# A shared network's inner width of 352 worked in pieces of 128, 128 and 96 instead of four times 88

## What was changed

The inner width is cut into three pieces, of 128, 128 and 96. Tiles that had 88 partitions have 128, and each instruction on a piece covers only the partitions of its own width. Since three is odd, the buffer of a piece is chosen by its running number instead of its number within the quarter. The host lays the down weights out in 384 rows of which the last 32 are zeros; they are loaded but not read.

```diff
--- before.py
+++ after.py
@@ -37,6 +37,7 @@
 HK, HD2 = 16, 8
 E, M, TOPK, GROUPS, TOPG, CAP = 64, 176, 6, 8, 3, 96
 MS = 352
+MS_PARTS = [(0, 128), (128, 128), (256, 96)]
 ROW = D + E
 SUMS = 2
 
@@ -1340,7 +1341,7 @@
         self.zeros = m.sb("p5_zeros", [P, D])
         self.gw = m.sb("p5_gw", [P, KT, E])
         self.sgu = m.sb("p5_sgu", [P, KT, 2, MS])
-        self.sd = m.sb("p5_sd", [M // 2, 2 * MS // M, D])
+        self.sd = m.sb("p5_sd", [P, len(MS_PARTS), D])
 
 
 def long_conv(nc, carry, ctxR, kpad, dcol, x1_dram, x1T_dram, kz_dram, gwT, sguT, sdT, rows_dram, sums_dram):
@@ -1486,8 +1487,7 @@
 
     free = iter(spent + spent_later)
     NT = TOK // P
-    MH = M // 2
-    SM = MS // MH
+    SM = len(MS_PARTS)
     MAIN, TAIL = M - P // 2, P // 2
     WROW = KT * 2 * M + D
     NPRE, NW, XPRE, NX, NY = 4, 16, 8, 12, 6
@@ -1542,15 +1542,15 @@
             one_hi = m.sb("p5_one_hi", [P, HT, HI, E])
             diag, summed, spread = (res[:].rearrange("p a n -> p (a n)")[:, lo:hi] for lo, hi in ((0, 768), (768, 816), (816, 1200)))
             found, found_i = m.sb("p5_found", [CAP, E]), m.sb("p5_missing", [CAP, E])
-            sg = [m.sb(f"p5_sg{i}", [MH, 512]) for i in range(2)]
-            gx = [m.sb(f"p5_gx{i}", [MH, 512]) for i in range(2)]
-            ux = [m.sb(f"p5_ux{i}", [MH, 512]) for i in range(2)]
-            hs = [m.sb(f"p5_hs{i}", [MH, SM, 512]) for i in range(2)]
+            sg = [m.sb(f"p5_sg{i}", [P, 512]) for i in range(2)]
+            gx = [m.sb(f"p5_gx{i}", [P, 512]) for i in range(2)]
+            ux = [m.sb(f"p5_ux{i}", [P, 512]) for i in range(2)]
+            hs = [m.sb(f"p5_hs{i}", [P, SM, 512]) for i in range(2)]
             rstats = [m.sb(f"p5_xstats{i}", [P, 4, 6]) for i in range(2)]
             rm, rr, rt, shift = ([m.sb(f"p5_x{n}{i}", [P, 4]) for i in range(2)] for n in ("mean", "rstd", "tmp", "shift"))
             ps_r = m.ps("p5_ps_r", [P, NT, E])
             ps_gu = [m.ps(f"p5_ps_gu{i}", [P, 512]) for i in range(4)]
-            ps_g, ps_u = [ps_gu[i][0:MH, :] for i in range(2)], [ps_gu[i + 2][0:MH, :] for i in range(2)]
+            ps_g, ps_u = ps_gu[0:2], ps_gu[2:4]
             ps_d = [m.ps(f"p5_ps_d{i}", [P, 512]) for i in range(2)]
             ps_c = ps_d[1][:, 0:E]
             flat_r = ps_r[:].rearrange("p t e -> p (t e)")
@@ -1608,14 +1608,15 @@
 
                 for n in range(LATE * SM):
                     q, s, i = n // SM, n % SM, n % 2
+                    part = slice(0, MS_PARTS[s][1])
                     pool.wait_ge(sig_done, n + 1)
                     pool.wait_ge(gx_done, n + 1)
-                    nc.gpsimd.tensor_tensor(out=gx[i][:], in0=gx[i][:], in1=sg[i][:], op=ALU.mult).then_inc(silu_done, 1)
+                    nc.gpsimd.tensor_tensor(out=gx[i][part, :], in0=gx[i][part, :], in1=sg[i][part, :], op=ALU.mult).then_inc(silu_done, 1)
                     pool.wait_ge(silu_done, n + 1)
                     pool.wait_ge(ux_done, n + 1)
                     if q >= 2:
                         pool.wait_ge(down_mm, (q - 1) * 4)
-                    nc.gpsimd.tensor_tensor(out=hs[q % 2][:, s, :], in0=gx[i][:], in1=ux[i][:], op=ALU.mult).then_inc(h_done, 1)
+                    nc.gpsimd.tensor_tensor(out=hs[q % 2][part, s, :], in0=gx[i][part, :], in1=ux[i][part, :], op=ALU.mult).then_inc(h_done, 1)
 
                 pool.wait_ge(rows_out, DMA)
                 pool.wait_ge(index_made, 1)
@@ -1655,9 +1656,10 @@
                     if n >= 2:
                         pe.wait_ge(gx_done, n - 1)
                         pe.wait_ge(ux_done, n - 1)
+                    lo, width = MS_PARTS[s]
                     for half, ps in ((0, ps_g), (1, ps_u)):
                         for k in range(KT):
-                            last = nc.tensor.matmul(ps[i], sgu[:, k, half, s * MH:(s + 1) * MH],
+                            last = nc.tensor.matmul(ps[i][0:width, :], sgu[:, k, half, lo:lo + width],
                                                     xT[:, k, q * 512:(q + 1) * 512], start=(k == 0), stop=(k == KT - 1))
                     last.then_inc(up_mm, 1)
 
@@ -1682,8 +1684,8 @@
                     for t in range(4):
                         if q * 4 + t >= 2:
                             pe.wait_ge(down_cp, q * 4 + t - 1)
-                        for s in range(SM):
-                            last = nc.tensor.matmul(ps_d[t % 2][:, 0:D], hs[q % 2][:, s, t * P:(t + 1) * P], sd[:, s, :],
+                        for s, (lo, width) in enumerate(MS_PARTS):
+                            last = nc.tensor.matmul(ps_d[t % 2][:, 0:D], hs[q % 2][0:width, s, t * P:(t + 1) * P], sd[0:width, s, :],
                                                     start=(s == 0), stop=(s == SM - 1))
                         last.then_inc(down_mm, 1)
 
@@ -1749,15 +1751,16 @@
 
                 def keep_up(q):
                     for s in range(SM):
-                        n, i = q * SM + s, s % 2
+                        n = q * SM + s
+                        i, part = n % 2, slice(0, MS_PARTS[s][1])
                         act.wait_ge(up_mm, n + 1)
                         if n >= 2:
                             act.wait_ge(h_done, min(n - 1, LATE * SM))
                         if n - 1 > LATE * SM:
                             act.wait_ge(h_late, n - 1 - LATE * SM)
-                        nc.scalar.activation(sg[i][:], ps_g[i], ACT.Sigmoid).then_inc(sig_done, 1)
-                        nc.scalar.copy(gx[i][:], ps_g[i]).then_inc(gx_done, 1)
-                        nc.scalar.copy(ux[i][:], ps_u[i]).then_inc(ux_done, 1)
+                        nc.scalar.activation(sg[i][part, :], ps_g[i][part, :], ACT.Sigmoid).then_inc(sig_done, 1)
+                        nc.scalar.copy(gx[i][part, :], ps_g[i][part, :]).then_inc(gx_done, 1)
+                        nc.scalar.copy(ux[i][part, :], ps_u[i][part, :]).then_inc(ux_done, 1)
 
                 def keep_down(q):
                     for t in range(4):
@@ -1900,14 +1903,15 @@
                 nc.vector.tensor_copy(index[:], found_i[:]).then_inc(index_made, 1)
 
                 for s in range(SM):
-                    n, i = LATE * SM + s, s % 2
+                    n = LATE * SM + s
+                    i, part = n % 2, slice(0, MS_PARTS[s][1])
                     dve.wait_ge(sig_done, n + 1)
                     dve.wait_ge(gx_done, n + 1)
-                    tt(out=gx[i][:], in0=gx[i][:], in1=sg[i][:], op=ALU.mult).then_inc(silu_late, 1)
+                    tt(out=gx[i][part, :], in0=gx[i][part, :], in1=sg[i][part, :], op=ALU.mult).then_inc(silu_late, 1)
                     dve.wait_ge(silu_late, s + 1)
                     dve.wait_ge(ux_done, n + 1)
                     dve.wait_ge(down_mm, (LATE - 1) * 4)
-                    tt(out=hs[LATE % 2][:, s, :], in0=gx[i][:], in1=ux[i][:], op=ALU.mult).then_inc(h_late, 1)
+                    tt(out=hs[LATE % 2][part, s, :], in0=gx[i][part, :], in1=ux[i][part, :], op=ALU.mult).then_inc(h_late, 1)
                 then(tt(out=over[:], in0=sel[:], in1=over[:], op=ALU.subtract))
                 tt(out=over[:], in0=over[:], in1=score, op=ALU.mult).then_inc(over_made, 1)
                 for q in range(4):
@@ -2224,7 +2228,9 @@
     wgu = np.concatenate([wgu, np.concatenate([wd[:, 0:main, :], np.zeros((E, P - main, D), np.float32)], 1)], 2)
     wd = wd[:, main:M, :]
     sgu = np.stack([f["Sg"], f["Su"]]).reshape(2, MS, KT, P).transpose(3, 2, 0, 1)
-    sd = f["Sd"].reshape(D, MS // (M // 2), M // 2).transpose(2, 1, 0)
+    sd = np.zeros((len(MS_PARTS) * P, D), np.float32)
+    sd[0:MS] = f["Sd"].T
+    sd = sd.reshape(len(MS_PARTS), P, D).transpose(1, 0, 2)
     return dict(
         gwT=c(f["gate_weight"].T), sguT=c(sgu), sdT=c(sd), wguT=c(wgu), wdT=c(wd),
         ctxR=c(ctx), kpad=kpad, dcol=c(np.asarray(i["L0_xattn_D"])[:, None]),
```

## The program it belongs to

```python
B, S, H = hidden_states.shape          # 16, 128, 256
E, M = (64, 176); MS = 352             # Sg, Su: (352, 256), Sd: (256, 352)
x = hidden_states.reshape(-1, H)
logits = x.astype(jnp.float32) @ gate_weight.astype(jnp.float32).T
scores = jax.nn.softmax(logits, axis=-1)
...
y = jnp.sum(yk * topk_w[..., None].astype(yk.dtype), axis=1)
shared = jax.nn.silu(x @ Sg.T) * (x @ Su.T) @ Sd.T
return (y + shared).reshape(B, S, H)
```

## Where the time went without the edit

| | before |
|---|---|
| median of 3 runs | 2683.45 us (2679.98 to 2697.99) |
| the profiled execution | 2684.88 us, span 2683.3 us |
| TensorE matmul (PE) busy | 2089.9 us, 78% |
| VectorE (DVE) busy | 1782.0 us, 66% |
| ScalarE (ACT) busy | 1171.2 us, 44% |
| GpSimd (POOL) busy | 949.7 us, 35% |

### Profiler output for the unedited kernel

One profiled execution on the slowest core, in us unless ns is written; L12 is line 12 of the kernel. 1 busy time (PEld: TensorE's weight loads), 2 busy tenths in 40 slices (PEclk: granted clock), 3 DMA queues, 4 the chain that ended last, 5 costly groups with the idle time before them and its releaser, 6 DMA issues. The chain is left out here.

```text
span 2683.3 us, 39123 instructions
## 1 busy us (share of the span) xinstructions
PE 2089.9 (78%) x11986; PEld 1431.6 (53%) x11986; DVE 1782.0 (66%) x4393; ACT 1171.2 (44%) x2701; POOL 949.7 (35%) x994
## 2 busy tenths in 40 slices
PE   7999999998366676666666665564999959898994
PEld 4555555554354555554555543453888723466673
DVE  4777777776567777777778786664655538663343
ACT  2555555555355555555545543452333200423332
POOL 1444444443322222222222222210544435434773
PEclk7999999999688888778777787787999979898896
DMA  2656665666246778898999999963422140209984
GB/s 84 124 117 122 122 121 116 123 123 122 80 125 171 195 201 233 207 245 240 264 268 280 297 295 270 275 173 108 121 86 86 55 168 20 73 15 274 233 202 115
DMA packets 633791, 439.18 MB, mean 164 GB/s; under 512 B 290736, under 2 KB 586544, under 8 KB 628360
## 3 DMA queue, kind: packets, MB, share of 16 engines
q1 hardware_dynamic: 520664, 267.21, 38.8%
q0 software_dynamic: 42016, 130.60, 18.9%
q10 hardware_dynamic: 70931, 39.23, 5.0%
HBM read 236.63 MB, written 191.84 MB: 160 GB/s over the span
## 5 line engine op out<-in xcount | busy, mean ns | idle before, releaser
L934 ACT ACTIVATE p_diag_o<-p_ident,p_gd 128x128 f32<-128x128 f32 x1152 | 360.7, 389 | 316.2 <-PE p_ps_o L890 313.6
L386 DVE SCALAR_TENSOR_TENSOR p_y<-p_ps_proj,p_w,p_y 128x508 f32<-128x508 f32 (+2 forms) x576 | 416.1, 741 | 117.9 <-ACT p_y L300 104.2
L890 PE MATMUL p_ps_o<-p_ws,p_diag_o 128*128 128x128 f32 x1792 | 335.6, 349 | 166.5 <-ACT p_diag_o L934 85.1
L890 PEld LDWEIGHTS p_ps_o<-p_ws,p_diag_o 128*128 128x128 f32 x1792 | 295.2, 249 | 235.4 <-DVE p_ws L626 86.1
L236 PE MATMUL p_ps_proj<-p_x,p_w 128*128 128x512 f32 x768 | 342.7, 596 | 2.7 <-ACT p_beta_t L291 2.7
L849 PE MATMUL p_ps_z<-p_turned,p_gcol 112*32 112x128 f32 x3584 | 150.5, 302 | 230.4 <-DMA p_turned<-history 229.7
L200 POOL TENSOR_TENSOR p_kq<-p_y,p_sig 128x512 f32<-128x512 f32 x128 | 162.3, 1271 | 380.4 <-ACT p_sig L311 379.7
L849 PEld LDWEIGHTS p_ps_z<-p_turned,p_gcol 112*32 112x32 f32 x3584 | 96.9, 119 | 291.5 <-DMA p_turned<-history 256.0
L576 DVE SCALAR_TENSOR_TENSOR p_zo<-p_ws,p_gd,p_zo 128x128 f32<-128x128 f32 x768 | 239.7, 347 | 3.4
L570 DVE TENSOR_TENSOR p_ws<-p_ws,p_dec 128x128 f32<-128x128 f32 (+2 forms) x192 | 119.1, 620 | 174.1 <-PE p_ps_o L890 173.9
L236 PEld LDWEIGHTS p_ps_proj<-p_x,p_w 128*128 128x128 f32 x768 | 141.9, 191 | 158.0 <-issue 154.7
(11 more groups left out here) (251 smaller groups left out, 3905.9 us busy)
## 6 DMA issues: line engine op xcount, KB each, us to landing
history<-p_hist SPq DMA_DIRECT2D x18, 2048.0 KB, 13.1
gram<-p_gram SPq DMA_DIRECT2D x64, 512.0 KB
p_w<-in_wguT SPq DMA_DIRECT2D x64, 480.0 KB
history_sums<-p_sums ACTq DMA_DIRECT2D x112, 256.0 KB, 5.1
p_zo<-history_sums POOLq DMA_DIRECT2D x28, 1024.0 KB, 11.7
decays<-p_dec SPq DMA_DIRECT2D x64, 256.0 KB, 2.3
beta_v<-p_bv SPq DMA_DIRECT2D x64, 256.0 KB, 2.5
p_dec<-decays POOLq DMA_DIRECT2D x32, 512.0 KB, 7.4
```

Source lines behind the costliest of these rows:

```text
L386: nc.vector.scalar_tensor_tensor(out=yv[:, :, s:], in0=pv[:, :, 0:T - s], scalar=par[j % 2][:, kind, TAPS - 1 - s:TAPS - s], in1=yv[:, :, ...
L890: nc.tensor.matmul(ps_o[s // 4 % 2][:, s % 4, :], diag_o[p // DO % NDO][:, p % DO, :], rows[:, r, :], start=(s % 4 == 0 and r == 0), stop= ...
L934: last = nc.scalar.activation(diag_o[n % NDO][:, p % DO, :], ident[:], ACT.Copy, scale=gd[g][:, r, s:s + 1])
```

## A guess before measuring

TensorE was taken to bound the kernel where the change acts. A gain of 8.5 us by the second table's end plus 6.9 us behind it made 15 us, less perhaps 1 us: 2669 us, range 2660 to 2682 us.

## On the chip

New time over old: 0.9956, so close to no change.

| | before | after |
|---|---|---|
| median of 20 runs each | 2683.72 us (2663.24 to 2700.02) | 2671.7 us (2653.31 to 2683.16) |
| ratio of times | | 0.9956, 95% interval 0.9936 to 0.9976 |
| span of the profiled execution | 2683.3 us | 2680.2 us |
| TensorE matmul busy, instructions | 2089.9 us, 11986 | 2068.9 us, 11922 |

The kernel became 12 us faster, with the interval from 6 to 17 us. The two profiled executions differ by only 3.1 us, and that is no contradiction. In the one after, the first up matmul starts at 2320.24 us instead of 2311.12, 9.1 us later, behind some 2300 us of work that the change leaves as it is but for a load of down weights 33 KB larger; in the eight traces of this study this start lies between 2302.97 and 2321.05 us.

A forecast was written before the change was run, and what follows sets the result against it.

The forecast's parts named there:

- about 21 us go from TensorE: Shared network's up and down products: each falls from 128 instructions to 96, taking 13.8 + 7.0 us off TensorE, not all reaching the end.
- a pass of another engine stays as long: Elementwise passes of the shared network: 16 pieces become 12, each as long as before, since a piece keeps 512 columns.
- the first two quarters gain about 5 us: First two up products end 6.9 us sooner, but following matmuls need VectorE's scan, ending at 2336.7: about 5 us gained.
- the middle, from down(0) to the second table: TensorE's work, 5.2 us shorter, finishes before VectorE's first one-hot tables, so VectorE sets the pace, with perhaps 3 us to gain.
- VectorE's second set of comparisons: VectorE's routing: 11.11 us against 2.77 us beside GpSimd's multiplies; perhaps 3 us to gain, but it then waits for the first table matmul.
- nothing is lost at the second table: End of the second run of one-hot matmuls: the gain there was put at 8.5 us.
- the last three pieces of up and two down products give 6.9 us in full: Behind the second table: 3.4 + 3.5 = 6.9 us less, all on the path, since TensorE alone leads there.
- the last store may take 1 us back: End of the shared network: the last store may give back 1 us of the 15 us gained.
- The way to no gain, a lower clock in the expert stage: Expert stage: granted clock lower by 0.06 over some 215 us of TensorE work costs 16 us, giving 2685 us; no separate chance.

## Looking back

### Why the prediction was right, and where a term was off

The stretch of the shared network runs from the first up matmul to the first transpose of the expert stage. The prediction said 2669 us, by 15 us less in the stretch of the shared network and 1 us at most given back; measured were 2671.7 us, 12.0 us less by the medians, and 13.2 us less in that stretch by the two traces, from 117.7 to 104.5 us. Down(0) is again the down product of the first quarter of tokens, and the first and the second table are the two runs of 64 matmuls over VectorE's one-hot masks.

The main cause: TensorE led this stretch and has 64 instructions less in it, 32 of the up product at 0.43 us and 32 of the down product at 0.22 us, since an instruction takes as long for 88 columns or rows as for 128. With just those instructions put back, on the same tiles and with the elementwise passes still at three pieces, the kernel took 2681.67 us against 2680.34 us before, a ratio of 0.9997 (0.9967 to 1.0028), and the stretch grew from 104.5 to 116.2 us. With three pieces of 88, which leaves 88 of the 352 inner columns out, the stretch was 104.4 us: it is the number of pieces that costs, and not their width.

The Trainium skill, TensorE: Matmul & The Clock Gate, Step-by-step: what each phase is for, says that a matmul's throughput goes by the columns that stream past the weights. By that rule a piece costs the same at any width, and the traces agree: 0.43 us for 512 streamed columns at 88 and at 128 columns of weights. The page's rate of one column a cycle would give some 0.21 us at 2.4 GHz, an estimate; for these float32 instructions the measured 0.43 us holds. The section LDWEIGHTS of the same page has the load grow with the columns of the weights; the traces agree in the sense of it, 161 ns at 88 and 190 ns at 128, and the load lies beside the matmuls.

Point by point:

- That about 21 us go from TensorE and not all of it reaches the end, because VectorE's routing runs beside, was right. So was that a pass of another engine stays as long: ScalarE's sigmoid takes 592 ns at 88 partitions and 597 at 128. After the change TensorE waits 1.18 and 2.30 us for VectorE ahead of the rank matmuls, 1.35 us ahead of the first table and 2.26 us ahead of the second, together 7.1 us; before, the only one of these waits was 0.56 us, ahead of the second table.
- That the first two quarters gain about 5 us was too much as a price for the change. The traces show 34.97 us before and 30.48 after up to the first down product, but 1.6 us of it is clock: in the trace before, from which the prediction was worked out, the granted clock stood at 0.72 over the first 6 us of the up matmuls. That the 5 us look nearly met in this pair of traces is luck. With all of TensorE's work put back and an even clock, this part took 33.37 us, so fewer instructions bring 2.9 us. Another 0.6 us is VectorE's scan, for which the rank matmuls wait: it ended 26.15 us behind the first up matmul instead of 25.56, where the prediction held it fixed.
- That the middle, from down(0) to the second table, gains 3.5 us more, paced by VectorE's one-hot tables, was right in size: 38.78 us before, 35.24 after, and 38.78 again with TensorE's work put back in that part alone. VectorE's second set of comparisons fell from 11.11 to 8.98 us, where up to 3 us were allowed, and that was hidden behind the wait for the first table, as was said. The 1.7 us less of down(1), between the two tables, brought nothing: VectorE builds its next masks (7.31 us) only when the first table's matmuls are done, so the second table starts 7.6 us behind the first one's end in both kernels.
- That nothing is lost at the second table was the step that failed. Counted from the first up matmul, the gain at the start of the table was 8.0 us, and at its end 6.4 us, where 8.5 were predicted: TensorE had waited 2.26 us, and the table's 64 instructions then took 12.35 us at a clock of 0.86, instead of 10.67 us. The prediction took VectorE's pace as the only price of the waits and had no term for the clock in this stretch.
- That the last three pieces of up and two down products give 6.9 us in full was right: from the end of the second table to the expert stage, 33.4 us became 26.6. With TensorE's work put back in this tail alone, the part from the second table on took 43.99 us, as before the change (43.93).
- That the last store may take 1 us back did not come: from the shared network's last transposes to the expert stage it is 5.2 us in both kernels.
- The way to no gain, a lower clock in the expert stage, did not come. Over the first 235 us of that stage the mean clock was 0.83 before and 0.86 after, and up to the end of the kernel the stage took 254.5 and 255.5 us.

What stays open is how the 12 us of the medians divide between the 13.2 us of the one pair of traces and what else varies. The clock over the first up matmuls was low in three of eight traces, and that costs the kernel before 1.6 us; in the changed kernel with only the work behind the second table put back, the wait for the scan hid it. The second table ran at a lower clock in four of the five traces with a wait of 2.3 to 2.6 us ahead of it, and in none of the three with 0.5 us. That the wait causes the lower clock is suggested by these counts and not shown.

How much of the gain needs the fewer elementwise passes is open too. By themselves they bring nothing. With four passes kept and matmuls for three pieces, which leaves 88 inner columns out, the stretch was 106.8 us in one trace and 112.4 us in another, where down(0) and the up product behind it ran at a low clock, and TensorE waited 1.7 and 0.8 us for ScalarE. Ten runs of that kernel took 2677.53 us against 2680.34 us, a ratio of 0.9996 (0.9966 to 1.0026). So fewer matmuls alone gained at most 9 us in whole time, and it is not shown that they give the 12 us without the fewer passes beside them.

### What to carry to other kernels

Cut a width that lies on partitions into as few pieces as tiles of 128 partitions allow, even uneven ones: here a piece cost the same instructions of the same length at 88 as at 128, 0.43 us for one of TensorE's up product and 0.6 us for a pass of ScalarE. Of the work that this takes from the engine that leads, count only what lies where no other engine is ready to lead; here 7 of 21 us became waits for VectorE. If the engine left waiting is TensorE, allow for its clock behind the wait.

### What the runs showed of the hardware

- Behind a short wait TensorE's clock can be lower. Behind 2.3 us of wait the second table, 64 matmuls over one-hot masks, took 12.35 us instead of 10.67 us in the same form in three kernels. With 6.9 us of useless matmuls put ahead of it the wait was 0.54 us, the table took 10.67 us, and the stretch grew by 1.9 us only. The Trainium skill, TensorE: Matmul & The Clock Gate, HAM oscillation, tells of tiles whose matmuls start at the lower clock behind each wait for data; the traces agree in part, with a granted clock of 0.86 behind 2.26 us of wait, and of 1.00 behind 0.54 us. In one trace with 2.27 us it was 1.00 all the same.
- With four passes and matmuls for three pieces, the down product of the first quarter took 10.61 us at a clock of 0.50 in one trace, where the rank matmuls ahead of it had waited 3.14 us. In another trace of the same kernel, without that wait, it took 5.45 us.
- In the changed kernel a multiply of GpSimd that started while VectorE built the first one-hot table (7.30 us in twelve instructions) took 7.97 us, instead of 1.27 us. The Trainium skill, SBUF — State Buffer, Who interferes with whom, has VectorE with two SBUF inputs and a GpSimd instruction that reads SBUF keep each other out; the trace agrees, since that multiply ended at 2368.84 us, 1.1 us behind VectorE's last instruction of the table.
